# Cross-attention over 8 batches: projections in 64-row tiles, the loop unrolled over a batch, values in two buffers

**Profile.** How to read it: one execution, slowest core, us unless ns; L and a number is a source line. 1 busy time by engine, 2 the same in 40 slices (tenths; PEclk the granted TensorE clock), 3 DMA queues, 4 the chain that set the end, 5 groups by cost and what they waited for, 6 DMA issues and landing times. The chain is left out here.

```text
span 2135.0 us, 54368 instructions
## 1 busy us (share of the span) xinstructions
PE 2023.2 (95%) x18012; PEld 1304.2 (61%) x18012; DVE 1490.9 (70%) x3052; ACT 1282.8 (60%) x2191; POOL 1648.0 (77%) x1681
## 2 busy tenths in 40 slices
PE   3899999999999999999999999999999999956998
PEld 2566666666666666666666666666666666534887
DVE  5567667777766776677667677766776677628997
ACT  2566666666666666666666666666666666624765
POOL 2788888888888888888888888888888888526886
PEclk8999999999999999999999999999999999978999
DMA  5333433444433343343333444333443433110110
GB/s 157 103 118 117 111 105 104 119 120 120 114 100 97 116 120 110 114 115 113 112 107 106 120 120 119 112 103 97 117 120 105 119 115 111 45 53 27 43 47 30
DMA packets 126217, 219.04 MB, mean 103 GB/s; under 512 B 17219, under 2 KB 42563, under 8 KB 125925
## 3 DMA queue, kind: packets, MB, share of 16 engines
q1 hardware_dynamic: 126132, 218.45, 35.1%
q0 software_dynamic: 48, 0.13, 0.1%
HBM read 120.99 MB, written 30.41 MB: 71 GB/s over the span
## 5 line engine op out<-in xcount | busy, mean ns | idle before, releaser
L543 POOL TENSOR_SCALAR probs<-probs,rinv 128x1024 f32<-128x1024 f32 x512 | 577.8, 1129 | 322.1 <-DVE rinv L801 306.9
L794 DVE CUSTOM_DVE_ANT_0 s_ps<-s_ps,mask_bias 128x1024 f32<-128x1024 f32 x512 | 627.2, 1225 | 32.2 <-PE s_ps L624 22.6
L732 ACT ACTIVATE probs<-s_ps,low 128x1024 f32<-128x1024 f32 x512 | 568.4, 1110 | 0.9 <-DVE low L794 0.9
L760 DVE COPY pt<-t_ps 128x512 f32<-128x512 f32 x512 | 351.1, 686 | 253.0 <-PE pv_ps L637 213.1
L708 ACT ACTIVATE pt<-t_ps 128x512 f32<-128x512 f32 x512 | 307.0, 600 | 355.7 <-PE pv_ps L637 287.4
L637 PE MATMUL pv_ps<-pt,v_now 128*64 128x512 f32 x2048 | 471.7, 603 | 0.9 <-DVE pt L760 0.9
L607 PEld LDWEIGHTS t_ps<-ident,probs 64*128 64x128 f32 x8192 | 295.9, 139 | 195.1 <-issue 170.3
L607 PE MATMUL t_ps<-ident,probs 64*128 64x64 f32 x8192 | 364.9, 229 | 14.9 <-DVE pt L760 6.4
L637 PEld LDWEIGHTS pv_ps<-pt,v_now 128*64 128x64 f32 x2048 | 136.8, 137 | 269.0 <-issue 268.9
L623 PE MATMUL s_ps<-k_hi,q_hi 64*128 64x512 f32 x512 | 242.3, 473 | 1.4 <-ACT probs L732 1.4
L624 PE MATMUL s_ps<-k_hi,q_hi 64*128 64x512 f32 x512 | 242.2, 473 | 0.0
(11 more groups left out here) (148 smaller groups left out, 4384.3 us busy)
## 6 DMA issues: line engine op xcount, KB each, us to landing
raw<-in_ctxT SPq DMA_DIRECT2D x128, 256.0 KB, 3.9
q_hi<-q_pair_hi SPq DMA_DIRECT2D x256, 128.0 KB, 2.9
q_lo<-q_pair_lo SPq DMA_DIRECT2D x256, 128.0 KB, 2.6
raw<-xn_scratch SPq DMA_DIRECT2D x64, 256.0 KB, 4.0
y_sb<-y_scratch SPq DMA_DIRECT2D x32, 512.0 KB, 4.0
y_scratch<-y_sb SPq DMA_DIRECT2D x32, 512.0 KB, 2.6
raw<-in_wk SPq DMA_DIRECT2D x32, 384.0 KB, 4.6
raw<-in_wq SPq DMA_DIRECT2D x32, 256.0 KB, 2.5
```

The costliest lines, as they stand in the source:

```text
L543: pool.tensor_scalar(tile, tile, rinv[:, t:t + 1], 1.0, ALU.mult, ALU.mult).then_inc(normed, 1)
L732: act.activation(probs[:, t % (2 * QT)], s_ps[:, t % 2], ACT.Exp, bias=low[:, t:t + 1], scale=-1.0, accum_out=rowsum[:, t:t + 1]).then_inc ...
L760: dve.tensor_copy(pt[:, j, 1], t_ps[:, 1]).then_inc(taken[1], 1)
L794: dve.tensor_tensor_reduce(out=tile, in0=tile, in1=bias, scale=1.0, scalar=LARGEST, op0=ALU.add, op1=ALU.min, accum_out=low[:, s:s + 1]).t ...
```

**Starting point.**

| what | before |
|---|---|
| median of 3 timed runs | 2134.14 us (2130.41 to 2136.34) |
| the profiled execution's own time | 2136.8 us |
| its span | 2135.0 us |
| PE busy | 2023.2 us (95%) |
| POOL busy | 1648.0 us (77%) |
| DVE busy | 1490.9 us (70%) |
| ACT busy | 1282.8 us (60%) |
| PE busy from 1000 to 1900 us | 880.68 of 900 us, granted clock 0.99 |
| mean traffic of the DMA queues | 103 GB/s |

**Computes.**

```python
q = x @ Wq.T
kv = context @ Wkv.T
k, v = jnp.split(kv, 2, axis=-1)
...
sim = jnp.einsum('bhid,bhjd->bhij', q, k) * SCALE
sim = jnp.where(mask[:, None, None, :], sim, max_neg)
attn = jax.nn.softmax(sim, axis=-1)
out = jnp.einsum('bhij,bhjd->bhid', attn, v)
out = out.transpose(0, 2, 1, 3).reshape(B, Nq, HEADS * DIM_HEAD)
return out @ Wout.T + b_out
...
x = x + _L0_xattn_ref(_layernorm(x, axis=-1), ctx_1024, ...)
x = x + _L0_ffn_ref(_layernorm(x, axis=-1), ...)
```

**Modification.** The projections of k, q, v and o are computed in tiles of 64 rows: each product becomes two matmuls, one on the lower and one on the upper 64 rows, which write to two banks of `m_ps`. For this every weight is held twice, the second time with the row halves exchanged; SyncE makes that copy by DMA after the split (4 transfers for wq, 16 for wk, 4 for wv a step). The layouts of the context, of the normalised x and of the weights follow. A unit of k now covers 256 keys in place of 512, for both row halves of its pair of heads (the chunks of x in the transposes stay in 128-row tiles). The product with the values writes to the first bank of `m_ps`, as the units do; `pv_ps` is gone. The loop's body holds the four steps of a batch, and contexts and x are split once a batch in place of once a step. Values go straight from PSUM to one of two buffers, in place of a raw copy and a second copy by GpSimd. Queries need 8 transfers a step in place of 16. The add of o is two instructions in place of one. In slots with the product of the values ScalarE and VectorE take the transposed chunk after the softmax work of the slot and not ahead of it. The output rows y are loaded and stored once a batch.

```diff
-UNITS = {0: ("v", 0, 1), 1: ("q", 0, 1), 3: ("k", 0, 2), 4: ("k", 0, 3), 5: ("v", 0, 2), 6: ("x", 1, 0), 7: ("v", 0, 3),
+UNITS = {0: ("v", 0, 1), 1: ("q", 0, 1), 3: ("k", 0, 2), 4: ("v", 0, 2), 5: ("k", 0, 3), 7: ("v", 0, 3),
          8: ("q", 1, 0), 9: ("o", -1, 0), 11: ("k", 1, 0), 12: ("o", -1, 1), 13: ("k", 1, 1), 15: ("v", 1, 0)}
+X_UNIT = 6
 PER_QUAD = {"k": 4, "q": 2, "v": 4, "o": 2, "x": 1}
 X_AHEAD = QT + 1
 
 JOBS = {0: [("us", -1, 0)], 2: [("wq", 1, 0)], 3: [("xn", 1, 0)], 4: [("xn", 1, 1)], 5: [("wk", 1, 0)],
-        8: [("us", -1, 1), ("vs", 0, 0)], 9: [("ctx", 1, 0)], 10: [("vs", 0, 1), ("ctx", 1, 1)], 11: [("ctx", 1, 2)],
-        12: [("ctx", 1, 3)], 13: [("wv", 1, 0)], 14: [("vs", 0, 2), ("vs", 0, 3)], 15: [("wo", 0, 0)]}
-PIECES = {"wo": 1, "wk": 1, "ctx": 4, "wq": 1, "xn": 2, "wv": 1, "vs": 4, "us": 2}
...
-WK_COLS = PAIR * 3 * DH
-RAW_COLS = DC * WK_COLS
-
...
+HALVES = 2
+CHUNKS = D // DH
+KEYS = 256
...
+def run_loop(eng, body):
+
+    body((-1, QUADS - 1))
+    for q in range(QUADS):
+        body((0, q))
+    with eng.Fori(1, B - 1) as b:
+        for q in range(QUADS):
+            body((b, q))
+    for q in range(QUADS):
+        body((B - 1, q))
+    body((B, 0))
...
-        v_raw = sb("v_raw", [P, KC, QUAD, DH])
-        v_now = sb("v_now", [P, QUAD, KC, DH])
+        v_sb = sb("v_sb", [P, 2, QUAD, KC, DH])
...
-        pv_ps = ctx.enter_context(nc.psum_tensor("pv_ps", [P, NQ], F32))
-        m_ps = ctx.enter_context(nc.psum_tensor("m_ps", [P, 512], F32))
+        m_ps = ctx.enter_context(nc.psum_tensor("m_ps", [P, HALVES, 512], F32))
...
+            def double_weights(at, kind):
+
+                if not valid(at, 1):
+                    return
+                hi, lo = {"wq": (wq_hi, wq_lo), "wk": (wk_hi, wk_lo), "wv": (wv_hi, wv_lo)}[kind]
+                wait_step(sp, split[kind], at, 2, 4)
+                for w in (hi, lo):
+                    for t in range(HALVES):
+                        own, other = slice(t * DH, (t + 1) * DH), slice((1 - t) * DH, (2 - t) * DH)
+                        if kind != "wk":
+                            sp.dma_start(w[own, DC:CHUNKS].bitcast(F32), w[other, 0:DC].bitcast(F32))\
+                                .then_inc(doubled[kind], 16)
+                        else:
+                            to = w[own, DC:CHUNKS].rearrange("p c (a h d) -> p c a h d", a=PAIR, h=2)
+                            src = w[other, 0:DC].rearrange("p c (a h d) -> p c a h d", a=PAIR, h=2)
+                            for h in range(2):
+                                for c in range(DC):
+                                    sp.dma_start(to[:, c, :, h].bitcast(F32), src[:, c, :, 1 - h].bitcast(F32))\
+                                        .then_inc(doubled[kind], 16)
...
-                for pair, dst in ((qp_hi, q_hi), (qp_lo, q_lo)):
-                    for h in range(2):
-                        src = pair[h * DH:(h + 1) * DH].bitcast(F32)
-                        for half in range(2):
-                            sp.dma_start(dst[half * DH:(half + 1) * DH, 2 * m + h].bitcast(F32), src)\
-                                .then_inc(q_copied[m], 16)
...
+                wait_step(sp, done["q"], at, PAIR, PAIR * dn + m + 1)
+                for q in (q_hi, q_lo):
+                    for t in range(HALVES):
+                        own, other = slice(t * DH, (t + 1) * DH), slice((1 - t) * DH, (2 - t) * DH)
+                        sp.dma_start(q[own, m, 1].bitcast(F32), q[other, m, 0].bitcast(F32)).then_inc(q_copied[m], 16)
...
-            def three(out, hi, lo, hi2, lo2, start, stop):
-
-                pe.matmul(out, hi, hi2, start=start, stop=False)
-                pe.matmul(out, hi, lo2, start=False, stop=False)
-                return pe.matmul(out, lo, hi2, start=False, stop=stop)
+            def in_halves(hi, lo, at_hi, at_lo, out, rows_in, rows_with, start, stop):
+
+                for w, v in ((hi, at_hi), (hi, at_lo), (lo, at_hi)):
+                    first, final = start and w is hi and v is at_hi, stop and w is lo
+                    for t in range(HALVES):
+                        rows = slice(t * DH, (t + 1) * DH)
+                        last = pe.matmul(out(t), rows_in(w[rows]), rows_with(v[rows]), start=first, stop=final)
+                return last
 
             def project(kind, m):
                 if kind == "k":
-                    pair, h = m // 2, m % 2
-                    first = pair * 3 * DH + h * DH
-                    cols = slice(first, first + P)
-                    for c in range(DC):
-                        last = three(m_ps[:], wk_hi[:, c, cols], wk_lo[:, c, cols], ctx_hi[:, h * DC + c],
-                                     ctx_lo[:, h * DC + c], c == 0, c == DC - 1)
+                    pair, sub = m // 2, m % 2
+                    for c in range(CHUNKS):
+                        last = in_halves(wk_hi, wk_lo, ctx_hi, ctx_lo,
+                                         lambda t: m_ps[:, t, 0:KEYS].rearrange("p (a k) -> p a k", a=2),
+                                         lambda w: w[:, c, pair * P:(pair + 1) * P],
+                                         lambda v: v[:, 2 * sub:2 * sub + 2, c], c == 0, c == CHUNKS - 1)
...
-                elif kind == "x":
-                    for c in range(DC):
-                        last = pe.transpose(m_ps[:, c * P:(c + 1) * P], x_n[:, c * P:(c + 1) * P], ident[:])
...
+                    for c in range(CHUNKS):
+                        last = in_halves(ctx_hi, ctx_lo, wv_hi, wv_lo, lambda t: m_ps[:, t, 0:D],
+                                         lambda w: w[:, m, c], lambda v: v[:, c], c == 0, c == CHUNKS - 1)
                 else:
                     for r in range(2):
                         qs = slice((2 * m + r) * P, (2 * m + r + 1) * P)
                         for g in range(PAIR):
-                            last = three(m_ps[:, r * D:(r + 1) * D], u_hi[:, g, qs], u_lo[:, g, qs],
-                                         wo_hi[:, g], wo_lo[:, g], g == 0, g == PAIR - 1)
+                            last = in_halves(u_hi, u_lo, wo_hi, wo_lo, lambda t: m_ps[:, t, r * D:(r + 1) * D],
+                                             lambda w: w[:, g, qs], lambda v: v[:, g], g == 0, g == PAIR - 1)
...
+            def taken_before(at, s):
+
+                for back in range(1, SLOTS):
+                    dn, slot = (s - back) // SLOTS, (s - back) % SLOTS
+                    if slot == X_UNIT and valid(at, dn + 1):
+                        wait_step(pe, done["x"], at, 1, dn + 2)
+                    if at_lag(slot, PV_LAG)[2] == QT - 1 and valid(at, dn + at_lag(slot, PV_LAG)[0]):
+                        wait_step(pe, u_ready, at, QUAD, QUAD * (dn + at_lag(slot, PV_LAG)[0]) + at_lag(slot, PV_LAG)[1] + 1)
+                        return
+                    if slot in UNITS and valid(at, dn + UNITS[slot][1]):
+                        kind, ahead, m = UNITS[slot]
+                        wait_step(pe, done[kind], at, PER_QUAD[kind], PER_QUAD[kind] * (dn + ahead) + m + 1)
+                        return
...
+                        taken_before(at, s)
+                        ready(at, kind, dn, m)
                         project(kind, m).then_inc(unit[kind], 1)
+                    if jv == QT - 1:
+                        taken_before(at, s)
+                    if s == X_UNIT and valid(at, 1):
+                        wait_step(pe, x_normed, at, 1, 2)
+                        for c in range(DC):
+                            last = pe.transpose(m_ps[:, 1, c * P:(c + 1) * P], x_n[:, c * P:(c + 1) * P], ident[:])
+                        last.then_inc(unit["x"], 1)
+                    if jv == QT - 1 and valid(at, dv):
+                        values(at, dv, gv, turns)
...
+                    burst = at_lag(s, PV_LAG)[2] == QT - 1
+                    if not burst and valid(at, dt):
+                        take_chunk(at, dt, gt, jt)
...
+                    if burst and valid(at, dt):
+                        take_chunk(at, dt, gt, jt)
...
+                    dve.tensor_tensor(dst, m_ps[:, 0], dst, ALU.add).then_inc(o_half, 1)
+                    wait_step(dve, o_half, at, 2, n + 1)
+                    dve.tensor_tensor(dst, m_ps[:, 1], dst, ALU.add).then_inc(done["o"], 1)
```

More of the change, by code:

```diff
@@ L86, in wait, with wait_batch, wait_step, turn @@
     eng.wait_ge(sem, per * i + off)
-def is_first(i):
-    return isinstance(i, int) and i < 0
+def wait_batch(eng, sem, at, per, off):
+    wait(eng, sem, at[0], per, off)
+def wait_step(eng, sem, at, per, off):
+    wait(eng, sem, at[0], per * QUADS, per * at[1] + off)
+def turn(at, dn):
+    return (at[1] + dn) % QUADS
+def has_job(at, kind, dn):
+    return valid(at, dn) and (kind not in ("xn", "ctx") or turn(at, dn) == 0)
+def is_first(at):
+    return isinstance(at[0], int) and at[0] < 0
 def stand_alone(eng, passed):
@@ L167, in _ @@
                 sp.wait_ge(copied, 1)
```

(181 more changed lines are left out.)

394 lines of the change are left out of this document (157 added, 237 removed).

**Outcome.** The kernel now needs 1.4% more time.

The kernel got slower: 2163.51 us (median of 4 runs, 2160.91 to 2167.73) against 2135.24 us before; the ratio is 1.0143, with a 95% interval of 1.0125 to 1.0161. The profiled execution has a time of 2164.09 us and a span of 2162.3 us; before it was a span of 2135.0 us.

A forecast was written before the change was run, and what follows sets the result against it. TensorE was taken to set the pace in the attention loop. Gains of 0.29, 0.11 and nothing for four units each made 1.6 us a step, 51 us over 32 steps, from 2135.24 to 2085 us; 8 in 10 between 2030 and 2135.

The forecast's parts named there:

- a gain of 1.6 us in each of 32 steps: Attention loop on TensorE: shorter changes between projection units and neighbours save 1.6 us a step, 51 us over 32 steps.
- The longer loop body: Attention loop: turns fall from 32 to 8, which gains a few us at most.
- strongest way to the other side: Weight copies (24 transfers a step, one queue) and m_ps waits hold TensorE 1 us more a step, near 2165; slower 0.17.
- The gain of one tile size: Projection units on TensorE: one row size mostly removes 0.29 us per change to and fro; ceiling 111 us.
- a unit behind a unit of v: Attention step on TensorE: four such units a step, each gaining 0.29 us.
- pairs of half-height matmuls keep the column rate: Projection units: twice the matmuls with half the rows, in two PSUM banks, add no net column time.
- Units behind k, q or o: Attention step: four such units, held by evacuations, start hardly earlier; each gains 0.11 us, the gap inside the unit.
- Units behind values: Attention step: four such units a step, with values now sharing m_ps, gain nothing.
- Where nothing was expected: GpSimd: less work from contexts split once a batch and no copies of values, but TensorE does not wait for it.

**Why the prediction was wrong.**

The forecast was 2085 us with a range from 2030 to 2135, faster, for a gain of 1.6 us in each of 32 steps. The kernel took 2163.51 us, 1.4% more than before. Three terms failed. The longer loop body was put at a small gain and cost 24.4 us. The copies of the weights stood in no term of the sum and cost 16.9 us. And of the 51 us that the steps were to gain, only about 16 came, since the waits for the shared PSUM bank were put too low. These three make up nearly all of the 78 us between forecast and measurement. The last is the largest of them, but it only made the gain smaller; the first two turned the gain into a loss.

**The main cause of the loss is the long loop body.** The body went from one step to the four of a batch. At each of the five jumps back to its start TensorE is idle for 2.5 to 3.2 us, GpSimd too waits for nothing but its own issue, and the others wait for TensorE; behind four of the five jumps TensorE then runs at the half clock for some microseconds. With the loop written out, and nothing else changed, the kernel after took 2139.07 us, 24.4 us less; 22.0 us of that lie at the jumps. With five steps in the body, and little but its loop changed, the kernel before took 2157.62 us, 24.0 us more. The forecast said that 32 turns falling to 8 would bring a few microseconds at most (by the code it is 30 turns with 29 jumps that fall to 6 with 5); the sign was wrong. In the kernel before a turn cost nothing that the trace shows: slots 15 and 0, on both sides of the jump (a slot is timed from one start of the transposes to the next), take 3.02 us each, no more than slot 7. Its instruction queues brought 0.33 and 0.13 MB in all, those of the kernel after 3.28 and 0.98 MB. With the loop written out, which is much more code, they brought 3.08 and 0.70 MB. So the short body isn't fetched again in its turns, and the long one is. The step of TensorE before holds 1052 matmuls and weight loads, the four of after 5648, counted in the traces. The Trainium skill, "Runtime: NRT & Kernel Launch", Instruction fetch mechanics, gives instruction memories of 2048 instructions on TensorE and 512 on most others, refilled in blocks that are fetched in sequence, and calls that mostly hidden; it warns that a taken branch to a target outside of the two blocks in reach has to wait for its fetch. By that, the trace agrees on both counts: straight code shows no stall, and a jump in the long body costs 4.9 us on average. That the wait is for the fetch itself is argued from the packets; no row shows it.

**The second cause is the queue behind the copies of weights.** The forecast's strongest way to the other side was that these copies and the waits for the bank hold TensorE by 1 us more in every step than the gaps give back. Its end, near 2165 us, was met, but by luck, and not by that mechanism: the steady step did get shorter. The 16 transfers for wk hold the queue for 10 to 12 us, so that contexts behind them arrive late at two places: before the first step, where scores start 13.7 us later, and at the end of each batch, where slot 13 takes 1 us more. With 4 transfers in their place, which leaves the heads of a pair unexchanged, the kernel took 2146.63 us, 16.9 us less: about 7.4 at the start, 7 at the ends of batches, and the rest in slot 11, 0.1 to 0.2 us a step. The other 6.2 us of the late start stay, and no run was made on them. With both causes taken away the kernel took 2123.79 us, faster than before by a ratio of 0.9961 (0.9950 to 0.9972).

**The gain of one tile size was real, and bigger per place than said.** The forecast had 0.29 us for a unit behind a unit of v. Slots 0, 1 and 8, whose unit follows a unit of v, went from 3.02, 2.98 and 2.99 us to 2.67: 0.31 to 0.35 us each. Slot 5 gave 0.87, as it also lost a wait for k by the exchange of two units. That pairs of half-height matmuls keep the column rate held as well, or nearly: 0.12 us for a pair of 256 columns, against 0.23 for one matmul of 512.

**What was taken back in the steady step was mis-sized.** The four products with the values in a step were given no term. They now wait for the bank: with the jumps taken out, slots 2, 6, 10 and 14, which hold them, are 0.19, 0.20, 0.28 and 0.20 us longer, 0.87 us a step together. Units behind k, q or o were said to gain 0.11 us; slots 4, 9, 12 and 13 are longer by 0.02 to 0.05 us instead, as the copy out of PSUM counts from the end of the unit before, and TensorE only comes sooner to wait. Units behind values were given nothing and lost 0.05 to 0.12 us. The step is 0.5 us shorter, not 1.6: 16 us over 31 steps where 51 had been written. (With the jumps in, it is 0.3 us shorter.) The kernel before with the shared bank alone lost 0.60 us a step and took 2150.92 us, 17.3 us more; its slots 6 and 10 kept their length. In slot 10 of the kernel after the wait ends with the second add of o, 7.7 us in 26 steps or 0.3 us each. How much of the other waits is the shared bank and how much the faster TensorE isn't settled. The bank can't simply be given back to the values: the second bank of `m_ps`, which the pairs write to, took the place of `pv_ps`. The Trainium skill, "TensorEngine Tiling (Array Packing)", Gotcha 1, says that different row tiles can't access the same PSUM bank at the same time; no run here shows that.

**Where nothing was expected, nothing came.** GpSimd lost 419 us of its 1648 us of work. TensorE had hardly waited for it, and the time shows nothing of it.

**What to carry to other kernels.**

When a loop is unrolled, look at what the body's instructions need on every engine, and at the instruction queues of the page: where they go from some twenty packets to one or two hundred, each jump back may stall TensorE and others with it (3 to 7 us here), which is cheap only if there are few jumps. Count each transfer of a serial queue as time for those behind it (0.65 to 0.82 us here): ask which load stands behind a burst of small ones, above all in the first pass, where nothing is ahead. And when a tile change takes gaps off the busiest engine, price every user of the buffer that it shortens the way to, the ones without a unit too: part of each gap was hiding a copy.

**What was not expected of the hardware.**

- A jump in a long body costs microseconds in two different kernels. That the totals are so near, 24.0 and 24.4 us for five jumps, is chance: at the jumps alone it is 28.8 us in the kernel before (4.0 to 7.0 each) and 22.0 us in the kernel after (3.0 to 6.0 each). In the first, the gap comes twice at four of the five jumps, such as 2.79 and 2.00 us, with part of a unit between them.
- The same code without jumps, with 188 instruction packets against 200 on the larger queue, shows no stall for issue in the loop.
- An idle stretch of 2.84 us on TensorE was followed by a granted clock of 0.62 over 4 us; the next transposes took 1.12 us in place of 0.66, and the first scores behind them 0.77 in place of 0.47. One of 1.75 us, some 14 us earlier, had been followed by 0.57 over 4 us, while one of 2.86 us at 520 us was followed by 1.00.
